# An LSTM's hidden state in the matmul's stationary rows: order of rows changed from batch, slice, part to slice, batch, part

**Profile.** How to read it: one execution, slowest core, us unless ns; L and a number is a source line. 1 busy time by engine, 2 the same in 40 slices (tenths; PEclk the granted TensorE clock), 3 DMA queues, 4 the chain that set the end, 5 groups by cost and what they waited for, 6 DMA issues and landing times.

```text
span 1987.5 us, 156983 instructions
## 1 busy us (share of the span) xinstructions
PE 1437.5 (72%) x67598; PEld 1097.7 (55%) x67598; DVE 1460.3 (73%) x7860; ACT 943.9 (47%) x3846; POOL 1.2 (0%) x9
## 2 busy tenths in 40 slices
PE   2677777777777777777777777777777777777764
PEld 1455555555555555555555555555555555555554
DVE  7577777777777777777777777777777777776765
ACT  2444444444444444444444444444444444444443
POOL 0000000000000000000000000000000000000000
PEclk9899999999999999999999999999999999999999
DMA  7211111111111111111111111111111111111100
GB/s 266 74 33 43 42 42 42 53 42 42 42 42 43 52 42 45 40 42 45 49 42 47 38 37 44 41 37 45 35 36 47 37 37 47 36 33 49 37 28 11
DMA packets 79681, 93.78 MB, mean 47 GB/s; under 512 B 4760, under 2 KB 70296, under 8 KB 78496
## 3 DMA queue, kind: packets, MB, share of 16 engines
q1 hardware_dynamic: 79648, 93.36, 15.6%
HBM read 17.84 MB, written 8.39 MB: 13 GB/s over the span
## 4 chain that ended last, share of the span: by engine, by line
PE 52%; DVE 34%; ACT 7%; issue 6%; DMA 1%; SPq 0%; DVEq 0%; ACTq 0%
PE rec L353 52%; DVE products L767 9%; DVE turned L752 8%; ACT gates L529 7%; DVE h_win L791 5%; DVE summed L759 4%; DVE h_win L783 4%; DVE gates L775 2%; DMA x_rows<-in_x_dram 1%; DVE h_now L785 1%; DVE wh_parts L738 0%; DVE wx_lo L597 0%; DVE most_parts L653 0%; PE p L353 0%; DVE staged L628 0%
## 5 line engine op out<-in xcount | busy, mean ns | idle before, releaser
L353 PE MATMUL rec<-wh_parts,h_win 128*32 128x128 f16 x65536 | 1013.4, 220 | 497.4 <-DVE h_win L791 492.1
L353 PEld LDWEIGHTS rec<-wh_parts,h_win 128*32 128x32 f16 x65536 | 938.2, 97 | 674.0 <-issue 672.0
L529 ACT ACTIVATE gates<-summed 128x64 f32<-128x64 f32 x1024 | 262.4, 256 | 511.3 <-DVE summed L759 511.3
L752 DVE STREAM_TRANSPOSE turned<-rec 128x128 f32<-128x128 f32 x1024 | 324.4, 317 | 179.3 <-PE rec L353 122.6
L543 ACT ACTIVATE b_raw_then_rows<-h_win 128x64 f16 (+1 forms) x512 | 250.2, 489 | 346.8 <-DVE h_win L791 346.8
L767 DVE SCALAR_TENSOR_TENSOR products<-gates 128x48 f32<-128x48 f32 x1024 | 207.7, 203 | 121.0 <-ACT gates L529 121.0
L535 ACT ACTIVATE tanh_c<-gates 128x16 f32<-128x16 f32 x1024 | 212.0, 207 | 131.8 <-DVE gates L775 131.8
L486 ACT ACTIVATE rec<-seeds 128x128 f32 (+1 forms) x1026 | 269.8, 263 | 8.4 <-DVE seeds L744 8.4
L783 DVE TENSOR_TENSOR h_win<-products,tanh_c 128x16 f16<-128x16 f32 x1024 | 232.8, 227 | 52.4
L791 DVE TENSOR_TENSOR h_win<-h_now,h_win 128x16 f16<-128x16 f32 x1024 | 237.2, 232 | 17.5
L759 DVE TENSOR_TENSOR summed<-turned 128x64 f32<-128x64 f32 x1024 | 228.9, 224 | 17.4
(11 more groups left out here) (111 smaller groups left out, 357.0 us busy)
## 6 DMA issues: line engine op xcount, KB each, us to landing
seeds<-staged SPq DMA_DIRECT2D x512, 128.0 KB
x_rows<-in_x_dram SPq DMA_DIRECT2D x32, 256.0 KB
out_dram<-b_raw_then_rows SPq DMA_DIRECT2D x32, 256.0 KB
seeds<-in_L_cond_Wx_dram SPq DMA_DIRECT2D x4, 1024.0 KB, 7.9
seeds<-in_L_cond_Wh_dram SPq DMA_DIRECT2D x4, 1024.0 KB, 19.7
b_raw_then_rows<-in_L_cond_b_dram SPq DMA_DIRECT2D x1, 1024.0 KB, 24.2
h_rows<-in_cond_dram SPq DMA_DIRECT2D x1, 16.0 KB
```

The lines of the kernel that those rows point to most:

```text
L353: m = nc.tensor.matmul(to[j * ROWS:(j + 1) * ROWS, :].rearrange("p (g f) -> p g f", g=GATES), window(win, k, q), by_gate(w)[:, k, :, q * C ...
L529: nc.scalar.activation(gates[cut][:, 0:GATES * GC], summed[cut][:, :], ACT.Tanh, scale=unit_reg).then_inc(s_gates[cut], 1)
L752: nc.vector.transpose(turned[u % 2][:, cut * GATES:(cut + 1) * GATES, :], rec[cut][:, 0:HALF].rearrange("p (g f) -> p g f", g=GATES)).then ...
```

**Starting point.**

| what | value |
|---|---|
| median of 3 runs | 1988.13 us (1985.45 to 1988.74) |
| the profiled execution | 1989.24 us, span 1987.5 us |
| PE busy | 1437.5 us (72%) |
| DVE busy | 1460.3 us (73%) |
| ACT busy | 943.9 us (47%) |
| chain that ended last | PE 52%, DVE 34%, ACT 7%, issue 6%, DMA 1% |
| granted clock, mean | 0.993 |

**Reference program.**

```python
# x (8, 512, 512), h0 = cond (8, 512), Wx and Wh (512, 2048), b (2048), all float32
xW = jnp.einsum('ntd,dg->ntg', x, Wx) + b
def step(carry, xw_t):
    prev_h, prev_c = carry
    a = xw_t + prev_h @ Wh
    i = jax.nn.sigmoid(a[:, :Hd])
    f = jax.nn.sigmoid(a[:, Hd:2 * Hd])
    o = jax.nn.sigmoid(a[:, 2 * Hd:3 * Hd])
    g = jnp.tanh(a[:, 3 * Hd:])
    next_c = f * prev_c + i * g
    next_h = o * jnp.tanh(next_c)
    return ((next_h, next_c), next_h)
(_, _), hs = jax.lax.scan(step, (h0, c0), jnp.swapaxes(xW, 0, 1))
return x + jnp.swapaxes(hs, 0, 1)
```

**Change tried.** A row of a strip was 4 x batch + 2 x slice + part and is now 16 x slice + 2 x batch + part. The buffer `h_win` grows from 34 to 48 columns for each slice of h, and `window` moves by 16 columns in place of 2. The operations that make h write and read in the order slice, batch; each seed transfer goes to every second partition of a half strip in place of every fourth of the strip. The count of instructions and the amount of data stay.

```diff
--- before.py
+++ after.py
@@ -58,9 +58,8 @@
     HALF = GATES * ROWS
     COLS = Q * C * HALF
     LANDED = 16 * Q * 2
-    SPREAD = ROWS // N
     GC = Q * N
-    WINDOW = ROWS + 2
+    WINDOW = 3 * GC
     assert K == 4 and GROUPS == PIECES and D == H and ST * N == P and COLS == 512 and 2 * Q * N == ROWS and XRING * 2 == BLOCKS
 
 
@@ -163,15 +162,11 @@
 
         def window(win, k, q):
 
-            at = 2 * (Q - 1 - q)
+            at = (Q - 1 - q) * GC
             return win[:, k, at:at + ROWS]
 
         def parts_of(win, slices, part):
-            return win[:, slices, 2 + part:2 + ROWS:SPREAD]
-
-        def batch_first(tile):
-
-            return tile.rearrange("p s b -> p b s")
+            return win[:, slices, GC + part:2 * GC:2]
 
         def seeds_at(step):
             return seeds[:, ds(step % RING, 1), :].rearrange("p t c -> p (t c)")
@@ -271,8 +266,8 @@
                 sp.wait_ge(s_evac, chunk + 1)
                 for part in range(2):
                     for q in range(Q):
-                        row = j * ROWS + Q * q + part
-                        sp.dma_start(seeds[row:(j + 1) * ROWS:SPREAD, ds(slot, ST), :],
+                        row = j * ROWS + q * GC
+                        sp.dma_start(seeds[row + part:row + GC:2, ds(slot, ST), :],
                                      staged[:, j * COLS + q * C * HALF:j * COLS + (q + 1) * C * HALF]).then_inc(done, 16)
 
             def store(blk):
@@ -541,7 +536,7 @@
                 act.wait_ge(s_h[C - 1], step + 2)
                 at = (step // ST) % HRING
                 nc.scalar.activation(h_hist[:, ds(at * K, K), :, :, ds(step % ST, 1)].rearrange("p k s b t -> p k s (b t)"),
-                                     h_win[u % 2][:, :, 2:].rearrange("p k (b z) -> p k z b", b=N)[:, :, 0:2, :],
+                                     h_win[u % 2][:, :, GC:2 * GC].rearrange("p k (b z) -> p k z b", b=N),
                                      ACT.Copy).then_inc(s_h_kept, 1)
 
             def keep_x_piece(turn, at):
@@ -776,19 +771,18 @@
                                                products[cut][:, 0:c], ALU.mult, ALU.add).then_inc(s_cell[cut], 1)
 
             def new_h(cut, turn, u):
-                high = batch_first(parts_of(h_win[u % 2], slice(cut, K, C), 0))
-                o_gate = products[cut][:, 2 * GC:]
+                o_gate, tanh = [t.rearrange("p (s b) -> p s b", s=Q) for t in (products[cut][:, 2 * GC:], tanh_c[cut][:, :])]
 
                 dve.wait_ge(s_tanh_c[cut], turn)
-                nc.vector.tensor_tensor(high, o_gate.rearrange("p (b s) -> p b s", s=Q),
-                                        tanh_c[cut][:, :].rearrange("p (b s) -> p b s", s=Q), ALU.mult)
-                nc.vector.tensor_tensor(h_now[u % 2][:, cut, :], o_gate, tanh_c[cut][:, :], ALU.mult).then_inc(s_h_made[cut], 1)
+                nc.vector.tensor_tensor(parts_of(h_win[u % 2], slice(cut, K, C), 0), o_gate, tanh, ALU.mult)
+                nc.vector.tensor_tensor(h_now[u % 2][:, cut, :], products[cut][:, 2 * GC:], tanh_c[cut][:, :], ALU.mult
+                                        ).then_inc(s_h_made[cut], 1)
 
             def split_h(cut, turn, u):
-                high, low = [batch_first(parts_of(h_win[u % 2], slice(cut, K, C), part)) for part in range(2)]
+                high, low = [parts_of(h_win[u % 2], slice(cut, K, C), part) for part in range(2)]
 
                 dve.wait_ge(s_h_made[cut], turn)
-                nc.vector.tensor_tensor(low, h_now[u % 2][:, cut, :].rearrange("p (b s) -> p b s", s=Q), high,
+                nc.vector.tensor_tensor(low, h_now[u % 2][:, cut, :].rearrange("p (s b) -> p s b", s=Q), high,
                                         ALU.subtract).then_inc(s_h[cut], 1)
 
             def one_step(turn, u):
```

**Predicted.** The prediction took a 512-step loop to bound the kernel, through a chain of PE, DVE and ACT ending in the low part's write. 45 ns plus 8 ns, 53 ns x 512 = 27 us, gave 1988 - 27 = 1961 us, range 1942 to 1988.

**Outcome.** The edit saved 0.93% of the run time.

The changed kernel takes 1969.63 us (median of 4 runs, 1968.32 to 1974.35), the kernel before beside it 1988.43 us: a ratio of 0.9907, 95% interval 0.9896 to 0.9919. It is 18.8 us, or 0.9%, faster.

The account below looks back on a forecast made before the run.

Parts of the forecast that it names:

- the chain of waits: Each of 512 steps, about 3.71 us: PE's products 2.0 us, DVE and ACT, then the low part's write releasing PE.
- the price of the pattern: High and low part's writes, 227 and 232 ns against 169 and 168 contiguous: about 60 ns each may belong to the pattern.
- three quarters of it, 45 ns: Low part's write, whose end releases PE: three quarters of the excess go, 45 ns a step counted in full.
- contiguous fp32 sources as part of the change: Two DVE writes and an ACT copy: eight rows of two become two of eight, 4 bytes apart, with contiguous fp32 sources.
- The argument that fp16 output by itself is not slow: DVE operations of 128 elements: contiguous fp16 output takes 292 ns, fp32 output 295, so fp16 alone doesn't explain the excess.
- 8 ns a step: High part's write, counted only by start distance to the next operation, 90 ns against 80 ns: 8 ns gained.
- the term set at nothing: Seed transfers: same bytes, issued several groups ahead, not showing in the chain; nothing counted.
- the rival that two parts in one 4-byte word might cost more: Low part's write: separately written halves of a word cost more, it grows 30 ns, 2003 us; slower 0.07.

**Why the prediction was right, and which of its terms were not.**

**The main cause.** The 18.8 us gained are two effects of opposite sign. The operation that writes the low part of h stands in the chain of every one of 512 steps, and its end releases PE. It fell from 232 to 179 ns, and the loop's common step (the median) from 3.709 to 3.655 us. With the old seed transfers kept beside the new rows, the kernel took 1961.4 us: the vector operations alone are worth 27.2 us. The new seed transfers, to every second partition, take 8.2 us of that back: 1969.6 us with them. Of these, 3.6 us are placed, between the staging of the first seeds and the first recurrent product.

**Where the kernel is bound: right.** The forecast read the chain of waits as PE, DVE, ACT, and the low part's write as its last link before PE. PE still resumes 0.14 us after that write ends, PE's stretch is still 2.0 us, and the step got shorter by what the write lost.

**The cost of the access pattern: right in kind, too small in size.** It took the 60 ns by which the two fp16 writes exceeded contiguous operations of the same 16 elements as the price of the pattern, and expected three quarters of it, 45 ns, to go. 53 ns went from the low part's write and 51 from the high part's. It counted contiguous fp32 sources as part of the change, but the kernel before already read them contiguously, and how the sources were read made no difference: 196 ns with sources 8 bytes apart and 196 with contiguous ones. The argument that fp16 output by itself is not slow held: both operations still write fp16 and are now within 8 to 11 ns of the contiguous fp32 ones (168 ns).

**The high part's write: the step was wrong.** The forecast counted 8 ns a step for it, from start distances of 90 against 80 ns. The operation fell by 51 ns, but the next one still starts 90 ns behind it. Its length is latency that the next instruction doesn't wait for. So the two terms were 45 + 8 = 53 ns, and what was measured is 53 + 0: the sum of 27 us was met by 27.2 us through two errors that cancelled.

**The transfers: the term set at nothing was wrong.** The forecast said that the seed transfers move the same bytes, are issued far ahead and don't show in the chain, and counted nothing. The bytes are the same, but the place where they land is not. The mean 1024-byte packet took 54 ns to every fourth partition, 62 to every second, and 132 to adjacent ones. "Issued groups ahead" holds in the loop and not for the first block, where the first recurrent product waits for the first seeds. Before, that wait had little to spare: their last packet had ended 1.1 us before they were used. After, it ended 2.7 us after PE had finished the product that is added to them. This moved the first product 3.6 us back. Put alone into the kernel before, the new destinations made it 7.5 us slower (95% interval 4.8 to 10.1). With this term the forecast would have been 1969 us in place of 1961; the measured 1969.6 us lay inside its range all the same.

The Trainium skill, "SBUF — State Buffer", section "Door 1: The DMA port swizzle", says that a transfer's speed depends on how many of 16 ports its partitions reach, and that four neighbouring partitions share one. By that mapping 8 partitions at every fourth reach 8 ports, at every second 4, adjacent ones 2. The order of the three packet times, 54, 62 and 132 ns, agrees; the step from 8 to 4 ports costs much less than that from 4 to 2.

**What in the pattern counted.** Five arrangements of the same 16 elements were measured, for the high and the low part. The sources are the fp32 operands.

| order of the elements in `h_win` | high, low (ns) |
|---|---|
| eight rows of two, a hop at each element, sources contiguous (before) | 227, 232 |
| two rows of eight, 8 bytes apart, sources 8 bytes apart | 196, 200 |
| two rows of eight, 8 bytes apart, sources contiguous | 196, 201 |
| two rows of eight, 4 bytes apart, sources contiguous (after) | 176, 179 |
| eight rows of two in the new layout, sources with a hop at each element | 228, 232 |

The loop order gives 31 ns and the closer step in `h_win` 20 ns. The second works only together with the first: the new layout with the old loop order took 228 and 232 ns. Contiguous fp32 sources gave nothing: not where the writes were 8 bytes apart (196 ns either way), and not where the writes hopped (227 ns with them, 228 without). The forecast had named the rival that two parts in one 4-byte word might cost more: they don't. The Trainium skill, "SBUF — State Buffer", in the same section "Door 1: The DMA port swizzle", says that consecutive accesses within a 16-byte line run at full rate and that each crossing to a new line is paid for. Here 4-byte steps put four elements in a line, 8-byte steps two, the hops one, and the times rise in that order, 176, 196, 227 ns.

**What stays open.** What the transfers cost beyond the start is not placed. In total they cost 8.2 us in the changed kernel, 7.5 us in the kernel before, and the new layout with the old loop order ends 4.1 us behind the kernel before. The traces of all three show 3.3 to 3.7 us of it at the start (18.2 to 18.5 us from staging to first product, against 14.8). The changed kernel's trace has 3.5 us more in its loop than the run with the old destinations, but there no wait for a seed shows, and beside the old writes the same new transfers left the loop no slower (3.713 and 3.714 us a step, 3.715 in the kernel before). Part of these 3.5 us, 1.1 us, is one stop of PE amid its products. In all eight traces that stop ends 1.4 to 1.6 us after a 16 KB packet of an instruction queue has landed, and with destinations side by side that packet came later and the stop grew from 0.59 to 4.15 us. That slower seed transfers hold up the loading of instructions fits this, but no run isolates it. The last 20 ns are shown for the high part's write by two runs, at 196 and 176 ns, in which its sources are the same and only its destination differs; there the distance of its two rows changed with the step, from 136 to 192 bytes. For the low part's write, the read of the high part changed as well.

**What to carry to other kernels.**

When the order of rows in a buffer changes, ask separately what it does to the engine that writes it in small pieces and what it does to each DMA that must land in the same order: here the first gave 27 us and the second took 8 us back. Look at the first use of a buffer as well as at the loop: a transfer that has slack in every step can still be waited for once. For a short operation in the chain, look at both its length, which counts when its end releases another engine, and its start distance to the next, which is all that counts when it does not. Before a layout is changed, try the loop order alone: it gave 32 of the 53 ns of the write in the chain (1973.6 us) with the old layout and the old transfers.

**What the runs showed of the hardware.**

- A transfer of 128 packets of 1024 bytes depends on where its 8 destination partitions lie: 54 ns a packet at a spacing of four, 62 at two, 132 side by side, in the mean. Adjacent partitions were the worst, at double the queue's share of the engines (31.6% against 15.6%).
- On DVE 16 elements of fp16 written with a hop at each took 227 ns, at 8-byte steps 196, at 4-byte steps 176, and a contiguous fp32 multiplication of the same operands 168. Reading the fp32 sources contiguously or 8 bytes apart made no difference (196 ns). The start of the next instruction was 90 ns away at 227 as at 176 ns.
- Half-words written 4 bytes apart, beside half-words that another instruction wrote, showed no penalty beyond the 8 to 11 ns that these writes take over a contiguous fp32 operation.
- PE stopped once near the end after 63 of its 128 products, 0.59 us in the kernel before and 4.15 us with the seed destinations side by side, and went on 1.5 and 1.6 us after a 16 KB packet of an instruction queue had landed.
